# A two-layer graph and expert network on one core: a sixth weight buffer, residual rows on ScalarE, and degree sums and graph weight moved to the last expert pairs

### Which function is being tuned?

```
x = x + ffn(layernorm(x))             # layer 0
ffn(y): normed = y * rsqrt(mean(y*y) + 1e-6) * ln_w
        probs = softmax(normed @ w_router); e = argmax(probs); cap 64 rows per expert
        out_e = relu(in_e @ wi[e]) @ wo[e]        # wi 768x384, wo 384x768, f32
        y + max(probs) * (out row if routed else normed)
xn = layernorm(x)                     # layer 1
gnn(xn): deg[col] += 1; dinv = rsqrt(deg)
         out[col] += (xn @ W)[row] * dinv[row] * dinv[col]; + b
```

### What does the change do?

Five things are done. A second output of ScalarE, scaled by `1 + rstd`, writes the residual rows in place of GpSimd's sum. A sixth weight buffer is made of free parts of `RTt` and `R2t`, and experts are given to buffers by a table. The graph weight is loaded after pair 8 and split by ScalarE after pair 12. The 200 degree matmuls stand between pair 12 and pair 14. Two pairs of semaphores are merged under new names.

```
@@ group order of TensorE
         g += [("hT", e)] + [("eo", e, i) for i in range(2)]
-    g += [("deg",)]
+        if e == E0 - 4:
+            g += [("deg",)]
@@ buffers
-        wiE = [w[:, 0:2304].rearrange("p (k n) -> p k n", k=KD) for w in EW]
-        woE = [w[:, 2304:4608].rearrange("p (c n) -> p c n", c=F0C) for w in EW]
+        wiE = [w.rearrange("p (k n) -> p k n", k=KD) for w in [w[:, 0:2304] for w in EW] + [RTt[:, 4608:6912]]]
+        woE = [w.rearrange("p (c n) -> p c n", c=F0C) for w in [w[:, 2304:4608] for w in EW] + [R2t[:, 4608:6912]]]
+        buffers0 = [0, 1, 2, 3, 4, 5, 1, 2, 3, 4, 5, 1, 2, 3, 5, 1]
         def place0(e):
-            return 1 + (e - 1) % 4 if e else 0
+            return buffers0[e]
         def loads0(e):
-            return 32 * ((e - 1) // 4 + 1 if e else 1)
+            return 32 * buffers0[:e + 1].count(buffers0[e])
+        def user0(e):
+            return max((n for n in range(e) if buffers0[n] == buffers0[e]), default=None)
@@ sync queue
             weights_of(4)
+            weights_of(5)
             for e in range(0, E0, 2):
                 after("eo", e, 1)
                 if e + 4 < E0:
                     tokens_of(e + 4)
-                for n in (e + 4, e + 5):
-                    if 4 < n < E0:
+                for n in range(E0):
+                    if user0(n) in (e, e + 1):
                         weights_of(n)
-                if e == 12:
+                if e == 8:
                     load(gW_in, kchunks(Wg1), "in_gW")
@@ TensorE, after the two "eo" groups of each pair
-            (after all pairs: wait for the counts, group "deg", 200 matmuls)
+                if e == E0 - 4:
+                    degrees()          # the same waits and the same 200 matmuls
@@ ScalarE
-            act.wait_ge(sem("y_factors"), 1)
+            act.wait_ge(sem("y_factors"), 2)
...
             do(A(G2[0:TP, :, :], G0[0:TP, :, :], ACT.Exp), sem("gate_exps"))
+            for t in range(T):
+                do(A(R1[0:TP, t, :], R1[0:TP, t, :], ACT.Identity, bias=y_shift[0:TP, t:t + 1], scale=gate0[0:TP, t:t + 1]), sem("y_added"))
...
-            act.wait_ge(sem("deg_copied"), 1)
-            do(A(dinv[0:TP, :], dinv[0:TP, :], ACT.Sqrt), sem("deg_root"))
             act.wait_ge(sem("in_gW"), 16)
+            filled(act, "eo", E0 - 4, 1)
             for k in range(KD):
                 do(A(gW[0][:, k, :], gW_in[:, k, :], ACT.Copy), sem("gW_high"))
+            emptied(act, "deg")
+            do(A(dinv[0:TP, :], dinv[0:TP, :], ACT.Sqrt), sem("deg_root"))
@@ GpSimd
-            for t in range(T):
-                pool.wait_ge(sem("y_rows"), t + 1)
-                do(g.tensor_tensor(R1[0:TP, t, :], R1[0:TP, t, :], R2[0:TP, t, :], ALU.add), sem("y_added"))
@@ VectorE
+            do(V.tensor_scalar(gate0[0:TP, :], rstd[0][0:TP, :], 1.0, None, ALU.add), sem("y_factors"))
...
-                    v.wait_ge(sem("y_added"), t + 1)
+                    v.wait_ge(sem("y_rows"), t + 1)
...
-            do(V.tensor_copy(gate0[0:TP, :], gc[:, 10, :]))
             do(V.tensor_copy(slot_s[0:TP, :], gc[:, 7, :]), sem("slots"))
+            v.wait_ge(sem("y_added"), T)
+            do(V.tensor_copy(gate0[0:TP, :], gc[:, 10, :]))
...
-                for t in range(2 * n - 6, 2 * n - 4) if n >= 3 else ():
+                for t in range(2 * n - 2, 2 * n) if 1 <= n <= T // 2 else ():
                     (the low parts of the counts of tile t)
-            (after all pairs: copy of the degrees)
+                if e == E0 - 4:
+                    filled(v, "deg")
+                    do(V.tensor_copy(dinv[0:TP, :], bank("deg")[0:TP, 0:T]), freed("deg"))
```

More of the change, by code:

```diff
@@ L365, in build @@
         EW = [CTt[:, 6250:10858], wk(0, 4608), wk(6500, 4608), wk(11108, 4608), R2t[:, 0:4608]]
-        wiE = [w[:, 0:2304].rearrange("p (k n) -> p k n", k=KD) for w in EW]
-        woE = [w[:, 2304:4608].rearrange("p (c n) -> p c n", c=F0C) for w in EW]
+        wiE = [w.rearrange("p (k n) -> p k n", k=KD) for w in [w[:, 0:2304] for w in EW] + [RTt[:, 4608:6912]]]
+        woE = [w.rearrange("p (c n) -> p c n", c=F0C) for w in [w[:, 2304:4608] for w in EW] + [R2t[:, 4608:6912]]]
+        buffers0 = [0, 1, 2, 3, 4, 5, 1, 2, 3, 4, 5, 1, 2, 3, 5, 1]
+        assert len(buffers0) == E0
         def place0(e):
-            return 1 + (e - 1) % 4 if e else 0
+            return buffers0[e]
         def loads0(e):
-            return 32 * ((e - 1) // 4 + 1 if e else 1)
+            return 32 * buffers0[:e + 1].count(buffers0[e])
+        def user0(e):
+            return max((n for n in range(e) if buffers0[n] == buffers0[e]), default=None)
         gplace = [wk(D * t if t < 8 else 11108 + D * (t - 8), D) for t in range(T)]
@@ L937, in _, with degrees @@
             close(mm(ps[0:TP, 160:320], ones[0:TP, 0:TP], oh, True, True))
+            def degrees():
+                pe.wait_ge(sem("counts_split"), T)
+                pe.wait_ge(sem("big_set"), 2)
+                ps = group("deg")
+                for t in range(T):
+                    for j in range(T):
+                        for a in range(2):
+                            ins = mm(ps[0:TP, t:t + 1], CT2[a][0:TP, j, t * TP:(t + 1) * TP], one16[0:TP, 0:1], j + a == 0, j + a == T)
+                close(ins)
             def turn_tokens(e):
@@ L971, in _ @@
                     close(ins)
-            pe.wait_ge(sem("counts_split"), T)
-            pe.wait_ge(sem("big_set"), 2)
-            ps = group("deg")
-            for t in range(T):
[L977 to L980, removed]
+                if e == E0 - 4:
+                    degrees()
             for t in range(T + 1):
@@ L1331, in _ @@
                     copied("mk", t + 1)
-                act.wait_ge(sem("k_sums"), t + 1)
-                do(A(small[0:TP, t:t + 1], small[0:TP, t:t + 1], ACT.Sqrt), sem("k_norms"))
+                act.wait_ge(sem("row_sums"), t + 1)
+                do(A(small[0:TP, t:t + 1], small[0:TP, t:t + 1], ACT.Sqrt), sem("row_norms"))
             def on_normed(t):
@@ L1341, in _ @@
                     copied("mq", t + 1)
-                act.wait_ge(sem("q_sums"), t + 1)
-                do(A(small[0:TP, 10 + t:11 + t], small[0:TP, 10 + t:11 + t], ACT.Sqrt), sem("q_norms"))
+                act.wait_ge(sem("row_sums"), T + t + 1)
+                do(A(small[0:TP, 10 + t:11 + t], small[0:TP, 10 + t:11 + t], ACT.Sqrt), sem("row_norms"))
                 root(0, t)
@@ L2002, in _ @@
             do(V.tensor_copy(slot_g[0:TP, :], gc[:, 9, :]))
+            do(V.tensor_copy(slot_s[0:TP, :], gc[:, 7, :]), sem("slots"))
+            v.wait_ge(sem("y_added"), T)
             do(V.tensor_copy(gate0[0:TP, :], gc[:, 10, :]))
-            do(V.tensor_copy(slot_s[0:TP, :], gc[:, 7, :]), sem("slots"))
             do.settle()
@@ L2017, in _ @@
                     do(V.tensor_copy(oE[n % 2][:, i * HALF:(i + 1) * HALF], bank("eo", e, i)[:, 0:HALF]), freed("eo", e, i))
-                for t in range(2 * n - 6, 2 * n - 4) if n >= 3 else ():
+                for t in range(2 * n - 2, 2 * n) if 1 <= n <= T // 2 else ():
                     v.wait_ge(sem("counts_high"), t + 1)
                     do(V.tensor_tensor(CT2[1][0:TP, t, :], CT[0:TP, t, :], CT2[0][0:TP, t, :], ALU.subtract), sem("counts_split"))
+                if e == E0 - 4:
+                    filled(v, "deg")
+                    do(V.tensor_copy(dinv[0:TP, :], bank("deg")[0:TP, 0:T]), freed("deg"))
+            v.wait_ge(sem("deg_root"), 1)
+            do(V.reciprocal(dinv[0:TP, :], dinv[0:TP, :]))
             do.settle()
[L2022 to L2025, removed]
             def norm_factors(c, name):
@@ L2074, in _ @@
                     emptied(v, "mk", t, i)
-                do(V.tensor_tensor_reduce(sq_[0:TP, :], kk[0:TP, :], kk[0:TP, :], 1.0, 0.0, ALU.mult, ALU.add, small[0:TP, t:t + 1]), sem("k_sums"))
-                v.wait_ge(sem("k_norms"), t + 1)
+                do(V.tensor_tensor_reduce(sq_[0:TP, :], kk[0:TP, :], kk[0:TP, :], 1.0, 0.0, ALU.mult, ALU.add, small[0:TP, t:t + 1]), sem("row_sums"))
+                v.wait_ge(sem("row_norms"), t + 1)
                 do(V.tensor_scalar(small[0:TP, t:t + 1], small[0:TP, t:t + 1], 1e-12, None, ALU.max))
@@ L2100, in _ @@
                     emptied(v, "mq", t, i)
-                do(V.tensor_tensor_reduce(sq_[0:TP, :], qq[0:TP, :], qq[0:TP, :], 1.0, 0.0, ALU.mult, ALU.add, small[0:TP, 10 + t:11 + t]), sem("q_sums"))
-                v.wait_ge(sem("q_norms"), t + 1)
+                do(V.tensor_tensor_reduce(sq_[0:TP, :], qq[0:TP, :], qq[0:TP, :], 1.0, 0.0, ALU.mult, ALU.add, small[0:TP, 10 + t:11 + t]), sem("row_sums"))
+                v.wait_ge(sem("row_norms"), T + t + 1)
                 do(V.tensor_scalar(small[0:TP, 10 + t:11 + t], small[0:TP, 10 + t:11 + t], 1e-12, None, ALU.max))
```

### What does the profiler show before the change?

One profiled execution on the slowest core, in us unless ns is written; L12 is line 12 of the kernel. 1 busy time (PEld: TensorE's weight loads), 2 busy tenths in 40 slices (PEclk: granted clock), 3 DMA queues, 4 the chain that ended last, 5 costly groups with the idle time before them and its releaser, 6 DMA issues.

```text
span 2518.8 us, 36659 instructions
## 1 busy us (share of the span) xinstructions
PE 1982.3 (79%) x13300; PEld 1523.1 (60%) x13300; DVE 1369.4 (54%) x2728; ACT 752.6 (30%) x1581; POOL 794.0 (32%) x719
## 2 busy tenths in 40 slices
PE   3968888899446998989986669557789999793991
PEld 2734655466336767767765557523668888683771
DVE  5587567755697737648367655711575124661101
ACT  2442222200543535345255343300240001220110
POOL 3650002100474446647344143330204310501002
PEclk9989999999768999999998889578799999895996
DMA  6210000021600000100000040278302100014553
GB/s 186 81 39 26 13 13 25 8 84 44 232 13 7 7 26 20 31 9 20 20 14 1 18 119 1 88 262 353 100 8 81 44 20 1 1 52 149 200 194 135
DMA packets 84320, 172.68 MB, mean 69 GB/s; under 512 B 20049, under 2 KB 50161, under 8 KB 80075
## 3 DMA queue, kind: packets, MB, share of 16 engines
q1 hardware_dynamic: 69211, 131.88, 15.6%
q0 software_dynamic: 12800, 32.85, 4.3%
q10 hardware_dynamic: 2160, 5.90, 0.6%
HBM read 134.61 MB, written 37.38 MB: 68 GB/s over the span
## 4 chain that ended last, share of the span: by engine, by line
PE 54%; DVE 24%; DMA 6%; issue 5%; ACT 5%; SPq 2%; POOL 2%; DVEq 1%; POOLq 0%; ACTq 0%
PE bank L627 13%; PE bank L628 13%; PE bank L629 13%; PE bank L623 9%; PE bank L712 3%; DVE WK L1807 3%; DVE WK L1623 3%; DVE WK L1813 2%; DVE R2t L1774 2%; DVE R1t L1831 2%; DVE WK L1835 2%; DMA WK<-in_L_ffn_wo_dram 2%; DMA R1t<-scr_xm 2%; PE bank L656 1%; ACT WK L1209 1%
## 5 line engine op out<-in xcount | busy, mean ns | idle before, releaser
L1478 POOL TENSOR_TENSOR WK<-WK 125x250 f32<-125x250 f32 x225 | 173.5, 771 | 295.0 <-DVE WK L1813 281.3
L627 PE MATMUL bank<-WK 125*128 125x250 f16 x800 | 228.9, 286 | 12.2 <-issue 12.2
L628 PE MATMUL bank<-WK 125*128 125x250 f16 x800 | 227.3, 284 | 0.0
L629 PE MATMUL bank<-WK 125*128 125x250 f16 x800 | 226.7, 283 | 0.0
L1481 POOL TENSOR_TENSOR WK<-WK 125x1250 f16<-125x1250 f32 x50 | 143.1, 2862 | 70.2 <-ACT WK L1192 70.2
L1704 DVE TENSOR_SCALAR CTt<-CTt 125x125 f16 x416 | 124.5, 299 | 56.6 <-issue 36.1
L1705 DVE TENSOR_SCALAR R1t<-CTt,MISC 125x500 f16 x416 | 152.0, 365 | 0.0
L1807 DVE SCALAR_TENSOR_TENSOR WK<-WK,MISC 125x1250 f32<-125x1250 f32 x50 | 116.6, 2332 | 54.3 <-ACT WK L1209 54.2
L627 PE MATMUL bank<-CTt,RTt 128*125 128x384 f16 x360 | 120.6, 335 | 28.3 <-DVE RTt L1621 28.3
L1079 ACT ACTIVATE WK<-bank 125x512 f16<-125x512 f32 (+2 forms) x172 | 86.6, 572 | 172.8 <-PE bank L629 158.1
L1217 ACT ACTIVATE WK<-WK,MISC 125x250 f32<-125x250 f32 x250 | 104.0, 491 | 92.3 <-DVE WK L1807 92.3
(11 more groups left out here) (367 smaller groups left out, 5599.9 us busy)
## 6 DMA issues: line engine op xcount, KB each, us to landing
CTt<-in_L_ffn_W_dram POOLq DMA_DIRECT2D x16, 1152.0 KB, 9.8
WK<-in_L_ffn_wi_dram SPq DMA_DIRECT2D x12, 1152.0 KB, 11.3
WK<-in_L_ffn_wo_dram SPq DMA_DIRECT2D x12, 1152.0 KB, 13.8
R1t<-in_L_gnn_W_dram SPq DMA_DIRECT2D x64, 128.0 KB, 2.3
WK<-in_L_mix_W_qkv_dram SPq DMA_DIRECT2D x18, 384.0 KB, 3.5
scr_in<-CTt SPq DMA_DIRECT2D x1, 6912.0 KB, 29.5
WK<-in_L_mix_w_qkv_dram SPq DMA_DIRECT2D x18, 384.0 KB, 3.1
CTt<-in_L_gnn_W_dram SPq DMA_DIRECT2D x4, 1536.0 KB, 10.7
```

The costliest lines, as they stand in the source:

```text
L627: nc.tensor.matmul(o, lhsT[0], rhs[0], start=first, stop=False)
L628: nc.tensor.matmul(o, lhsT[0], rhs[1], start=False, stop=False)
L629: return nc.tensor.matmul(o, lhsT[1], rhs[0], start=False, stop=last)
L1478: do(g.tensor_tensor(S, U[0:TP, 0, :] if t == 1 else S, U[0:TP, t, :], ALU.add), sem("P_sums") if t == t0 + HT - 1 else None)
```

### What were the times without the change?

| | |
|---|---|
| median of 3 runs | 2525.51 us (2522.39 to 2528.26) |
| the profiled execution's own time | 2520.54 us |
| its span | 2518.8 us |
| busy PE / DVE / ACT / POOL | 1982.3 / 1369.4 / 752.6 / 794.0 us |
| chain that ended last | PE 54%, DVE 24%, DMA 6%, issue 5%, ACT 5% |
| granted TensorE clock, mean | 0.891 |

### Faster or slower?

Change in run time: -0.44%.

The changed kernel takes 2516.39 us, the median of 5 runs (2512.09 to 2519.01), and the kernel before on the same chip 2528.26 us (2522.39 to 2530.17): a ratio of 0.9956, 95% interval 0.9940 to 0.9973. By the medians alone it is 11.9 us less (0.9953). The profiled execution has a span of 2510.4 us, 8.4 us less than before.

The account below looks back on a forecast made before the run. The prediction took the weight stream to bound the eight expert pairs. Gains of 3 us in front and 12 behind the last pair, less 4 for a late pair 14, made 11: 2525.5 becomes about 2514 us, range 2503 to 2522.

Parts of the forecast that it names:

- The time, 2514 us forecast: Whole kernel: 2525.5 us becomes about 2514, 2503 to 2522 in 8 of 10 cases; faster by over 0.2% at 0.79.
- Pair 12 ends at 1740 to 1747 us: Expert pairs: about 20.5 MB up to expert 13 at 366 to 410 GB/s end pair 12 then, not at 1750.5.
- Pair 6, forecast to start near 1689 us: Expert pairs: the sixth buffer loads expert 5 some 17 us earlier, so pair 6 starts then and not at 1696.
- Pair 14 ends between 1770 and 1777 us: Last pair: after pair 12 come 19.1 us of degree matmuls and 11 us of pair 14; before, it ended at 1768.4.
- The gain behind the last pair, 12 us: Last pair to first gathered row: only store and gather remain, about 15.5 us instead of 27.7, saving 12 us.
- The prefetch pays for the degrees rather than giving anything by itself. The gain is behind it.: Expert pairs and tail: the sixth buffer's earlier loads only offset the moved degree matmuls; 12 us are saved after the last pair.
- 3 + 12 - 4: Whole kernel: 3 us in front plus 12 behind the last pair, less 4 for pair 14 ending late, make 11 us.
- the -4: Last pair: the sum's deduction for pair 14 ending late, put at 1 to 8 us.
- The front, 3 us, by a shorter chain to the first tile: Before the experts: GpSimd's 1.82 us sum leaves the chain and the first VectorE product no longer runs beside it, 3 us.
- The tiles behind the first: Before the experts: the tiles after the first are paced by TensorE, 3.17 us each, and give nothing.
- The strongest way to slower: Pairs 12 to 14: graph weight uses up prefetch, pair 12 no earlier than 1750.5, pair 14 ends 1784, about 2527 us; slower 0.07.
- rows that it called issues of stores: Expert pairs: store issues at 1668.75, 1678.71 and 1688.83 were taken to show that TensorE needs about 10 us a pair.

### Why the time came out as predicted, and the reason given for it did not

**The main cause.** The largest part of the gain comes from the sixth weight buffer. Before, TensorE waited 20.7 us for expert weights, and the transfers stood still while pairs held the buffers (29.92 MB between 1650 and 1745 us). With the buffer they run on nearly without gaps (35.35 MB), no wait for weights is left before the last pair, and pair 12 ends 91.5 us after the first routed rows are read, not 99.5. With the degrees and the graph weight left behind the last pair and all else changed, the kernel took 2508.32 us (0.9933 of before), at least as fast as the whole change (2516.39 us, 0.9956). Its trace, from the first read to the first gathered row, is 12.4 us shorter than before: 8.3 in the pairs, most of it by the buffer (two traces with five buffers differ by 2.2 us there), and 4.0 in the tail, where the low parts of the counts are ready earlier and the degree matmuls run at a higher clock. The residual rows on ScalarE add 3.0 us in front.

By the times alone the parts can't be ranked. With five buffers and the degrees moved the kernel kept about half of the gain, 0.9977, most of it from the residual rows; with GpSimd's sum put back and all else changed it was 0.9975. The traces rank them, 6.8 us for the buffer with the degrees in their new place, against 3.0.

**The time, 2514 us forecast.** Right: 2516.39, and a ratio of 0.9956 against the 0.9954 that 2514 of 2525.5 makes.

**Pair 12 ends at 1740 to 1747 us.** Right, 1742.1. It had been worked out from bytes and rate: 20.5 MB up to expert 13, at 366 to 410 GB/s. The rate was 401 GB/s between 1680 and 1745 us. Pair 6, forecast to start near 1689 us, was taken up at 1686.9, and then waited 3.5 us for routed rows. That the stream bounds the pairs also held: with the routed rows read a pair earlier, 7.1 of 9.0 us of waits only changed their name.

**Pair 14 ends between 1770 and 1777 us.** Right, 1771.7. The degrees take 17.3 us there, where 19.1 were put, and the rest of the stretch 12.3, where 11 were put; with 10 matmuls in place of 200 the stretch between the last two pairs shrank from 29.6 to 19.5 us, so 10.1 us are exposed.

**The gain behind the last pair, 12 us.** Right as a size: store and gather alone take 15.3 us, against 27.7 before. But 4.0 us of it need no move, as the tail was 23.7 us with the degrees and the graph weight put back in it; the forecast put nothing for the low parts of the counts.

**"The prefetch pays for the degrees rather than giving anything by itself. The gain is behind it."** This is the step that failed. The sum had three terms, 3 + 12 - 4, and the -4 was itself a difference: the buffer's gain less the price of the degrees in their new place. The buffer and the move were netted there, and the tail's 12 us then looked like the profit. Netted by what belongs together, the traces of before and after say that the tail gave 12.4 us and the degrees' new place cost 11.7, so nearly nothing, and that the pairs up to 12 gave 8.0. The kernel with only the move undone says it more strongly: on top of the buffer the move saved 8.4 us in the tail (15.3 against 23.7) and cost 12.8 between the last pairs (29.6 against 16.8), and with 0.7 us of difference up to pair 12 it made the first gathered row 3.6 us later (136.4 us after the first read, against 132.8). A forecast of the whole change could not show the mistake, since the sum doesn't depend on how it is split; only undoing one part could.

**The front, 3 us, by a shorter chain to the first tile.** Right: 65.9 us on the average of six traces from ScalarE's first row to the first read of routed rows, against 68.7 and 69.1 us with GpSimd's sum. The profiled execution after the change alone would show 1.9. The tiles behind the first were paced by TensorE, 3.17 us each, before and after, as forecast.

**What was not foreseen.** With a full queue the 384 KB of routed rows come behind the weights issued for earlier pairs: TensorE waited 9.0 us for them where it had waited 1.0. The Trainium skill, "DMA: Bandwidth & Descriptors", section "Queues, rings and completion order", says that each DMA engine consumes the descriptors of a ring in order; the trace agrees, as a read issued at 1687.09 held the chain for 7.29 us behind four transfers of 1152 KB issued between 1677.5 and 1679.0.

**A reading that was loose.** The prediction timed the pairs, about 10 us apart, by rows that it called issues of stores. They are issues of the reads of routed rows. These mark the ends of pairs as well, and nothing in the sum changes.

**The strongest way to slower**, about 2527 us (by its own terms, 15.6 us late less 15, it is 2526), had the graph weight use up the prefetch. It didn't: in the kernel with ten degree matmuls, where the graph weight goes ahead, TensorE took up pair 14 98.6 us after the first read, and after 97.6 us in the kernel where the graph weight goes behind those weights.

### What carries over to other kernels?

Price a compound change by its parts, each with what belongs to it: what a moved block costs in the new place stands against what it saves in the old one, and a buffer's gain stands alone. Before work is moved off the tail, look at what else could run beside it there: with the degrees and the graph weight behind the last pair, 8.3 us of the tail came from what VectorE and ScalarE did in program order ahead of the gathered rows, 1.9 us of it waiting for the degrees and 6.4 in the root and the splits behind them. With the degrees taken after the first gathered row, the splits made early and the matmuls left where they had been, the kernel took 2505.67 us (0.9925). And when prefetch fills a queue, look at the small transfers that share it.

### What did the runs show of the hardware?

The degree matmuls have one column and a full load of weights each. The windows of the changed kernel (us, PE busy, PEld busy, DVE, ACT, POOL, granted clock, DMA share, GB/s) show the clock fall while TensorE counts as busy throughout:

```profile
1731.00:1742.00 11.00, 9.53 (x60) 4.43 (x56) 3.11 (x5) 1.39 (x3) 0.00 (x0) 1.00 0.99 391
1742.00:1750.00 8.00, 8.00 (x116) 8.00 (x115) 0.56 (x1) 0.00 (x0) 0.00 (x0) 0.81 0.87 303
1750.00:1759.20 9.20, 9.20 (x88) 9.20 (x87) 0.00 (x0) 0.00 (x0) 0.00 (x0) 0.50 0.01 2
1759.20:1765.50 6.30, 6.30 (x26) 2.43 (x25) 0.17 (x1) 0.00 (x0) 0.00 (x0) 0.62 0.00 0
```

It goes from 2.4 to 1.2 GHz within the degrees, and the first matmuls of pair 14 run at the lower level for part of their time. That was hardly an extra price here: with ten degree matmuls TensorE stood idle in the same place and its clock was down as well (0.67 in the same part of pair 14), and the first 24 matmuls of the pair took 6.0 us, against 6.4 in the changed kernel. The Trainium skill, "TensorE: Matmul & The Clock Gate", section "What's actually happening", has the clock set by how busy the array has been recently. By the busy time of the profile these rows differ from that, as the clock fell while it was whole; no run here shows what in the degrees brings the clock down.

VectorE's product of two tensors (125 x 768, f32) took 2.34 us (median) beside GpSimd's sum and 1.01 us without it. That agrees with the Trainium skill, "SBUF — State Buffer", section "SBUF: two separate sides", by which a VectorE operation with two SBUF inputs and a GpSimd operation that reads SBUF exclude each other.

The weight stream, with rows read and stored beside it, ran at 401 GB/s over 65 us.
